# Attention's row shifts turned by VectorE in 32x32 blocks, and a fourth PSUM bank for the exponentials

## The chip, the cores and the metric

One core of one Trainium2 chip runs the whole kernel. The metric is the device time of one execution in microseconds (us), the median of several runs. A change of more than 0.5% (about 8 us) is what such a measurement can tell from none.

## What is computed

One layer of a hybrid network on x of 8 x 512 x 256, in fp32: causal attention with 16 heads of 16 channels, a convolution of three taps over its result that gives new queries, a second causal attention with the same k and v, a gated mixture of 8 experts, a distance attention, and the mixture again. The change touches only the causal attention, which runs twice:

```python
def _causal_attn(q, k, v):
    scale = 1.0 / math.sqrt(q.shape[-1])
    scores = jnp.einsum('bthd,bshd->bhts', q, k) * scale
    t = q.shape[1]
    mask = jnp.tril(jnp.ones((t, t), dtype=bool))
    scores = jnp.where(mask, scores, -jnp.inf)
    attn = jax.nn.softmax(scores, axis=-1)
    return jnp.einsum('bhts,bshd->bthd', attn, v)
...
ctx = _causal_attn(q, k, v)
...
q2 = conv_out.transpose(0, 2, 1).reshape(b, s, NUM_HEADS, HEAD_DIM)
ctx2 = _causal_attn(q2, k, v)
```

## The kernel before

The function `attention` (from L655) is called twice. The work is cut into 32 groups: one batch row and four of its 16 heads. Five engines run programs of their own, written out by hand, and meet on semaphores. There is no planner; the order on an engine is the order of its code. A loop of four groups to a turn of the loop holds the middle of each program, and the first and last groups are written out.

Softmax needs a maximum for each query before the exponentials. So a group's scores are made twice. First the scores with queries on the partitions (`max_scores`, L873), over which VectorE takes maxima in blocks of 128 keys (`maxima`, L804). From these `shift_down` (L809) makes the negated maximum of each query: a tile of 128 partitions by 16 columns (4 heads by 4 query blocks). This shift is turned into 16 rows of 128, and SyncE's queue copies the rows by DMA into an extra row of the q tile (`store_shifts`, L707). Later the scores are made again with keys on the partitions (`exp_scores`, L886); the row of ones in k and the shift row in q subtract the maximum inside the matmul. ScalarE then exponentiates a full bank (`exponentials`, L778), and TensorE multiplies by v (`weigh`, L915). The causal mask is added by two small matmuls of a unit (`hide`, L866).

A group is ten units, numbered 0 to 9. A unit is one PSUM bank of 128 x 512 scores for one pair of heads. TensorE's step for group i goes through u = 0 to 9 and makes, side by side, the exp scores of unit u of group i and the max scores of unit u of group i + 2. The two use different halves of the array's rows: for even u the exp scores use the lower 64 partitions (half 0) and the max scores the upper 64 (half 1), for odd u the other way round. Units stand in the order exp scores, max scores, then the masks of both. `weigh` for the group before runs after units 2, 5 and 8 (`WEIGH_AT`) and uses all rows of the array.

The PSUM has eight banks. The max scores rotate through banks 0 to 2 and the exp scores through banks 3 to 5, both by `bank_of(u)`: units 0 to 8 by u modulo 3, and unit 9 on the second bank of the three. Bank 6 collects `weigh`, bank 7 holds the turned shift. So the bank of unit 1 was last used by unit 9 of the step before, in both sets: before its exp scores TensorE waits for ScalarE to have read that unit, and before its max scores for VectorE to have reduced it.

The shift is turned by TensorE: ahead of unit 3 (`TURN_AT`) `turn_shift` multiplies the shift tile by the identity into bank 7 (L859), and VectorE's `shift_to_rows` copies the bank out (L815). In VectorE's program that copy stands between the maxima of unit 1 and of unit 2. ScalarE's program copies bank 6 out (`take_pv`, L773) between the exponentials of units 8 and 9.

```python
def bank_of(u):
    return u % 3 if u < UNITS - 1 else 1
...
max_bank, exp_bank, pv_bank = sh.psum[0:3], sh.psum[3:6], sh.psum[6]
shift_bank = sh.psum[7]
```

Of the kernel before, what the change touches and what calls it, by code (L numbers as in the profile page):

```python
# [451 lines left out]
UNITS = TILES * KINDS  # L452
RING = NG
WEIGH_AT = {2: (0,), 5: (1, 3), 8: (2,)}
TURN_AT = 3
BY_BATCH = (RING + 2, 5)
READY = {0: 6, 1: 8, 3: 8, 2: 10}
LATER = ((0, slice(0, P), slice(0, P)), (1, slice(TILE, P), slice(0, TILE)))
# [4 lines left out]
    return u % 3 if u < UNITS - 1 else 1  # L463


BANK_BEFORE = [max(u for u in range(UNITS) if bank_of(u) == bank) - UNITS for bank in range(3)]


def unit_before(u):

    return BANK_BEFORE[u] if u < 3 else max(n for n in range(u) if bank_of(n) == bank_of(u))


def max_tile(u):
# [19 lines left out]
    return weighed[bass.ds(NG * b, NG), :, 1, 0].rearrange("g h (n t) -> (g h) n t", t=H * S // P)  # L494


class HeadBuffers:


    def __init__(self, nc, ctx):  # L500
        sb = lambda n: ctx.enter_context(nc.sbuf_tensor(n, [P, PER_TILE, S], F32R))
        self.q, self.k = [sb(f"q{i}") for i in range(RING)], [sb(f"k{i}") for i in range(RING)]

        self.conv_w = ctx.enter_context(nc.sbuf_tensor("conv_w_raw", [P, KT, TAPS * D], F32))
        small = lambda n, s, d=F32: [ctx.enter_context(nc.sbuf_tensor(f"{n}{i}", s, d)) for i in range(2)]
        self.block_max, self.shift = small("block_max", [P, GH, TT * TT]), small("shift", [P, GH * TT])
        self.shift_rows = small("shift_rows", [GH * TT, P], F32R)


class HeadLoads:  # L510
# [139 lines left out]
def attention(nc, sh, name, heads, v_ones, after):  # L650
# [6 lines left out]
    with ExitStack() as ctx:  # L657
# [5 lines left out]
        block_max, shift, shift_rows = heads.block_max, heads.shift, heads.shift_rows  # L663
        raw = [sb(f"raw{i}", [P, S]) for i in two]
        v = [sb(f"v{i}", [P, TT, GH * 32]) for i in ring]
        max_bank, exp_bank, pv_bank = sh.psum[0:3], sh.psum[3:6], sh.psum[6]
        shift_bank = sh.psum[7]

        s_v = [sem(f"v{i}") for i in ring]
        s_fill = sem("fill")  # L670
        s_max_made, s_max_read = sem("max_made"), sem("max_read")
        s_shift, s_shift_turned, s_shift_rows = sem("shift"), sem("shift_turned"), sem("shift_rows")
# [28 lines left out]
        with nc.Block() as block:  # L701
            @block.sync
            def _(sp):
                def store_shifts(i, r):

                    sp.wait_ge(s_shift_rows, i + 1)
                    sp.dma_start(heads.place(q[r], ROWS, [[TILE * heads.ROW, TILES], [1, heads.ROW]]),  # L707
                                 shift_rows[r % 2][:, :].bitcast(F32)).then_inc(s_shifted[r], 16)
# [12 lines left out]
                heads.load(sp, 0, 3)  # L721
                heads.wait_stores(sp)
                load_v(0, 0)

                def step(i, r, turn):
                    if there(i, 3) and not is_first(i):
                        nr = (r + 3) % RING
                        sp.wait_ge(s_exp_made, UNITS * i)
                        heads.load(sp, turn + (r + 3) // RING, nr)
                    if there(i, 1):  # L730
                        store_shifts(i + 1, (r + 1) % RING)
                        if not is_first(i):
# [31 lines left out]
            def _(act):  # L764
# [10 lines left out]
                def exponentials(i, r, units):  # L775
                    for u in units:
                        act.wait_ge(s_exp_made, UNITS * i + u + 1)
                        act.activation(probs[r % 2][:, u, :], exp_bank[bank_of(u)][:, :], ACT.Exp,  # L778
                                       scale=SCALE).then_inc(s_exp_read, 1)

                def step(i, r, turn):
# [10 lines left out]
            def _(dve):  # L792
# [13 lines left out]
                def shift_down(i, r):  # L806

                    dve.wait_ge(s_max_read, UNITS * (i + 1))
                    dve.tensor_reduce(shift[r % 2][:, :].rearrange("p (h j i) -> p h i j", j=2, i=2),  # L809
                                      block_max[r % 2][:, :, :].rearrange("p h (i j c) -> p h i j c", i=2, j=2), AX.X,  # L810
                                      ALU.max, negate=True).then_inc(s_shift, 1)

                def shift_to_rows(i, r):
                    dve.wait_ge(s_shift_turned, i + 1)
                    dve.tensor_copy(shift_rows[r % 2][:, :], shift_bank[0:GH * TT, 0:P]).then_inc(s_shift_rows, 1)  # L815

                for j in range(2):
                    dve.memset(block_max[j][:, :, :], NEG).then_inc(s_fill, 1)
                dve.wait_ge(s_fill, 2)
                maxima(0, 0, range(UNITS))  # L820
                shift_down(0, 0)
                maxima(1, 1, [0, 1])
                shift_to_rows(0, 0)
                maxima(1, 1, range(2, UNITS))

                def step(i, r, turn):
                    far, near = there(i, 2), there(i, 1)
                    if near:
                        shift_down(i + 1, r + 1)
                    if far:  # L830
                        maxima(i + 2, r + 2, [0, 1])
                    if near:
                        shift_to_rows(i + 1, r + 1)
                    if far:
                        maxima(i + 2, r + 2, range(2, UNITS // 2))
                    if ends_batch(i, r, 2):
# [9 lines left out]
            def _(pe):  # L846
                pe.sem_inc(s_pv, 1)

                def wait_bank(s_read, i, u):

                    if not (is_first(i) and u < len(BANK_BEFORE)):
                        pe.wait_ge(s_read, UNITS * i + unit_before(u) + 1)

                def turn_shift(i, r):

                    pe.wait_ge(s_shift, i + 1)
                    if not is_first(i):
                        pe.wait_ge(s_shift_rows, i)
                    pe.transpose(shift_bank[0:GH * TT, 0:P], shift[r % 2][:, :], sh.ident[:, :]).then_inc(s_shift_turned, 1)  # L859

                def hide(bank, at, diagonal, masks, part, last):

# [4 lines left out]

                def max_scores(i, r, u, n):
                    if n == 0:
                        wait_bank(s_max_read, i, u)  # L870
# [9 lines left out]

                def exp_scores(i, r, u, n):
                    if n == 0:
                        wait_bank(s_exp_read, i, u)
                    at = TILE * exp_tile(u)
                    for h, kt, c, w in EXP_UNITS[u // TILES][n:n + 1]:
                        pe.matmul(exp_bank[bank_of(u)][:, c:c + w], k[r][at:at + ROWS + 1, h, kt * P:(kt + 1) * P],  # L886
                                  q[r][at:at + ROWS + 1, h, kt * P:S], start=(c == 0), stop=False, skip_group_check=True)

                def exp_hide(i, r, u, n):
                    mm = hide(exp_bank[bank_of(u)], TILE * exp_tile(u), EXP_DIAGONAL[u // TILES], sh.earlier, EARLIER[n], n == 1)  # L890
                    if n == 1:
                        mm.then_inc(s_exp_made, 1)

# [29 lines left out]
                    units(None, (0, 0, u))  # L923
                pe.wait_ge(s_loaded[1], 16 * heads.COUNT)
                for u in range(UNITS):
                    if u == TURN_AT:
                        turn_shift(0, 0)
                    units(None, (1, 1, u))

                def step(i, r, turn):  # L930
                    far, near, before = there(i, 2), there(i, 1), there(i, -1) and not is_first(i)
# [843 lines left out]
```

## Time and profile before

| what | value |
|---|---|
| median of 3 runs | 1562.03 us (1559.16 to 1564.96) |
| the profiled execution's own time | 1567.17 us |
| its span, first to last instruction | 1565.6 us |
| TensorE busy | 1387.1 us, 89% of the span |
| VectorE busy | 982.8 us, 63% |
| ScalarE busy | 766.8 us, 49% |
| GpSimd busy | 198.2 us, 13% |
| mean granted TensorE clock | 0.932 |

The profile names engines PE (TensorE matmuls), PEld (its weight loads), DVE (VectorE), ACT (ScalarE), POOL (GpSimd) and SP (SyncE; SPq is its DMA queue). A row of the timeline gives the start of a run of like instructions, the time they span, the engine, the line and what is written and read, with the number of instructions and, in brackets, how long the engine had been idle before and who released it. The granted clock is a share of full speed: 1.00 is 2.4 GHz, 0.50 is 1.2 GHz. The first attention lies at 114 to 410 us, the second at 500 to 793 us.

### The profile page before, as it was taken

How to read it: one execution, taken by the hardware profiler on the slowest of the kernel's cores; microseconds unless marked ns; L12 is line 12 of the kernel's file. 1: busy time of each engine (PE TensorE's matmuls, PEld its weight loads, DVE VectorE, ACT ScalarE, POOL GpSimd, SP SyncE). 2: the span in 40 equal slices, each digit the busy share in tenths (PEclk: the TensorE clock that was granted, in tenths of full speed). 3: DMA queues.
4: the chain of work that ended last, by engine and by line, in shares of the span. 5: the costliest groups of instructions: out<-in, count | busy, mean ns of one | idle time of the engine just before them, and what ended most of it. 6: DMA issues, size and time to landing. Idle time of an engine off the chain costs nothing. (4 is left out here: it accounts for less than half of the span.)

```text
span 1565.6 us, 31549 instructions
## 1 busy us (share of the span) xinstructions
PE 1387.1 (89%) x10596; PEld 1029.5 (66%) x10596; DVE 982.8 (63%) x1895; ACT 766.8 (49%) x1267; POOL 198.2 (13%) x224
## 2 busy tenths in 40 slices
PE   5969999999698999999945779999799999689998
PEld 4756666666376666666534558888587778468886
DVE  5757777778223777777727855565656666454444
ACT  2323767677321566767722235555443443245554
POOL 4100000000121000000026320000122221200000
PEclk9985999999799699999976889999899999789999
DMA  8994676766277466666543100000000000000000
GB/s 285 378 376 118 155 162 152 162 151 139 94 287 253 104 164 153 154 159 153 127 149 109 38 28 1 1 0 1 4 0 1 1 0 1 1 10 19 27 27 27
DMA packets 103077, 163.06 MB, mean 104 GB/s; under 512 B 10784, under 2 KB 53408, under 8 KB 101728
## 3 DMA queue, kind: packets, MB, share of 16 engines
q1 hardware_dynamic: 102112, 161.28, 36.4%
q0 software_dynamic: 896, 0.92, 0.2%
q8 instruction: 36, 0.59, 0.2%
q14 instruction: 33, 0.27, 0.1%
HBM read 94.01 MB, written 67.63 MB: 103 GB/s over the span
## 5 line engine op out<-in xcount | busy, mean ns | idle before, releaser
L778 ACT ACTIVATE attn_probs<-bank 128x512 f32<-128x512 f32 x640 | 347.7, 597 | 213.6 <-PE bank L866 210.8
L804 DVE TENSOR_REDUCE block_max<-bank 128x4 f32<-128x512 f32 x640 | 407.5, 679 | 61.2 <-PE bank L866 60.5
L873 PE MATMUL bank<-k,q 48*128 48x512 f32 (+3 forms) x1024 | 314.9, 401 | 19.5 <-PEq L278 12.9
L886 PE MATMUL bank<-q,k 49*128 49x512 f32 (+3 forms) x1024 | 305.8, 374 | 15.8 <-ACT attn_probs L778 14.6
L1372 PE MATMUL bank<-xt_sb,ffn_w 128*128 128x512 f32 (+1 forms) x1024 | 287.7, 403 | 6.4 <-POOL rounded L1256 6.4
L1278 ACT ACTIVATE spare<-bank,ffn_bias_e,ffn_share 128x512 f32<-128x512 f32 x256 | 199.1, 780 | 190.7 <-PE bank L1372 165.5
L1316 DVE TENSOR_TENSOR spare<-spare 128x512 f32<-128x512 f32 x224 | 154.3, 691 | 176.4 <-ACT spare L1278 176.4
L1372 PEld LDWEIGHTS bank<-xt_sb,ffn_w 128*128 128x128 f32 x1024 | 195.1, 193 | 51.7 <-POOL rounded L1256 6.6
L886 PEld LDWEIGHTS bank<-q,k 49*128 49x128 f32 x1024 | 164.8, 193 | 76.3 <-ACT attn_probs L778 60.7
L866 PE MATMUL bank<-later,pick 64*128 64x128 bf16 (+2 forms) x1280 | 203.6, 244 | 0.0
L866 PE MATMUL bank<-earlier,pick 64*128 64x128 bf16 (+2 forms) x1280 | 196.6, 238 | 0.0
L873 PEld LDWEIGHTS bank<-k,q 48*128 48x128 f32 x1024 | 171.8, 199 | 26.6 <-issue 17.0
L915 PE MATMUL bank<-attn_probs,attn_v 128*32 128x512 f32 (+3 forms) x2048 | 180.3, 449 | 0.7 <-issue 0.7
L1372 PE MATMUL bank<-xt_sb,rounded 128*128 128x512 f32 (+1 forms) x512 | 162.3, 399 | 0.0
L1372 PEld LDWEIGHTS bank<-xt_sb,rounded 128*128 128x128 f32 x512 | 98.1, 192 | 22.0
L866 PEld LDWEIGHTS bank<-later,pick 64*128 64x128 bf16 x1280 | 75.3, 100 | 21.0 <-issue 3.8
L1023 PE MATMUL bank<-rounded 128*128 128x512 f32 x288 | 70.7, 405 | 17.5 <-PEq L701 12.6
L866 PEld LDWEIGHTS bank<-earlier,pick 64*128 64x128 bf16 x1280 | 72.5, 98 | 16.0 <-issue 1.5
L915 PEld LDWEIGHTS bank<-attn_probs,attn_v 128*32 128x32 f32 x2048 | 47.8, 109 | 51.9 <-issue 34.8
L1023 PEld LDWEIGHTS bank<-rounded 128*128 128x128 f32 x288 | 55.2, 194 | 33.0 <-issue 19.7
L1504 ACT ACTIVATE spare<-spare,dist_k_norm 128x512 f32<-128x512 f32 x32 | 23.0, 717 | 91.4 <-DVE spare L1575 91.4
L752 POOL DMA_DIRECT2D attn_sums<-weighed x14 | 7.7, 550 | 435.1 <-DMA weighed<-attn_raw 435.1
(148 smaller groups left out, 1614.5 us busy)
## 6 DMA issues: line engine op xcount, KB each, us to landing
k<-k_parts SPq DMA_DIRECT2D x128, 192.0 KB, 3.6
q<-q_parts SPq DMA_DIRECT2D x128, 192.0 KB, 4.3
attn_v<-v_ones SPq DMA_DIRECT2D x64, 256.0 KB, 3.7
weighed<-attn_raw SPq DMA_DIRECT2D x64, 256.0 KB, 2.0
q_parts<-qkv_out_parts SPq DMA_DIRECT2D x16, 512.0 KB, 5.9
k_parts<-qkv_out_parts SPq DMA_DIRECT2D x16, 512.0 KB, 5.3
v_ones<-qkv_v SPq DMA_DIRECT2D x8, 1024.0 KB, 7.0
spare<-weighed SPq DMA_DIRECT2D x32, 256.0 KB
```

Source lines behind the costliest of these rows:

```text
L752: pool.dma_start(sums[:, :], sums_of(sh.weighed, turn - 1)).then_inc(s_sums, 16)
L778: act.activation(probs[r % 2][:, u, :], exp_bank[bank_of(u)][:, :], ACT.Exp, scale=SCALE).then_inc(s_exp_read, 1)
L804: dve.tensor_reduce(out, blocks, AX.X, ALU.max).then_inc(s_max_read, 1)
L866: return pe.matmul(out, sh.pick[at:at + TILE, half, :], mask, start=False, stop=last, skip_group_check=True)
L873: pe.matmul(max_bank[bank_of(u)][:, c:c + w], q[r][at:at + ROWS, h, qt * P:(qt + 1) * P], k[r][at:at + ROWS, h, 0:w], start=(c == 0), stop ...
L886: pe.matmul(exp_bank[bank_of(u)][:, c:c + w], k[r][at:at + ROWS + 1, h, kt * P:(kt + 1) * P], q[r][at:at + ROWS + 1, h, kt * P:S], start=( ...
L915: mm = pe.matmul(pv_bank[32 * h:32 * (h + 1), kt * P:S], v[r][:, kt, 32 * h:32 * (h + 1)], probs[r % 2][:, u, c:c + S - kt * P], start=(kt ...
L1023: mm = pe.matmul(out.banks[u][:, :], wp[wi][:, k, at:at + P], c[p][xi][k][:, t:t + S], start=(t == 0 and i == 0 and k == 0), stop=(t == TA ...
L1278: act.activation((acc[p][m] if e == 0 else relu[m])[:, :], unit_bank[(KT * e + m) % 4][:, :], ACT.Relu, scale=share[:, e:e + 1], bias=bias ...
L1316: dve.tensor_tensor(acc[p][m][:, :], acc[p][m][:, :], relu[m][:, :], ALU.add).then_inc(s_acc, 1)
L1372: mm = pe.matmul(unit_bank[u % 4][:, :], wp[wi][:, k, e, m * P:(m + 1) * P], sh.xt[:, xi, k, bass.ds(S * b, S)], start=(i == 0 and k == 0) ...
L1504: act.activation(probs[:, t, :], probs[:, t, :], ACT.Exp, bias=k_norm[p][:, t:t + 1]).then_inc(s_kernel, 1)
```

## The change

The 128 x 16 shift tile becomes 128 x 32, its upper 16 columns zeroed once. VectorE turns it itself with four transposes of 32 x 32 (a `STREAM_TRANSPOSE` each), which write side by side into a tile of 32 rows by 128 in SBUF; the DMA takes the first 16 rows. The four stand directly behind `shift_down`, and the first waits for it. TensorE's `turn_shift` and VectorE's copy out of PSUM are gone, and with them bank 7's use: the exponentials now rotate through four banks (3 to 6), counted on over the groups, and `weigh` moves to bank 7. The max scores keep their three banks and their order. The row tile is plain fp32 where it was rounded to fp32r.

```diff
-TURN_AT = 3
+EXP_BANKS = 4
+def exp_bank_of(r, u):
+    return (UNITS * r + u) % EXP_BANKS
+SQUARE = 32
...
-        self.block_max, self.shift = small("block_max", [P, GH, TT * TT]), small("shift", [P, GH * TT])
-        self.shift_rows = small("shift_rows", [GH * TT, P], F32R)
+        self.block_max, self.shift = small("block_max", [P, GH, TT * TT]), small("shift", [P, SQUARE])
+        self.shift_rows = small("shift_rows", [SQUARE, P])
...
-        max_bank, exp_bank, pv_bank = sh.psum[0:3], sh.psum[3:6], sh.psum[6]
-        shift_bank = sh.psum[7]
+        max_bank, exp_bank, pv_bank = sh.psum[0:3], sh.psum[3:3 + EXP_BANKS], sh.psum[7]
...
                 def shift_to_rows(i, r):
-                    dve.wait_ge(s_shift_turned, i + 1)
-                    dve.tensor_copy(shift_rows[r % 2][:, :], shift_bank[0:GH * TT, 0:P]).then_inc(s_shift_rows, 1)
+                    dve.wait_ge(s_shift, i + 1)
+                    for a in range(0, P, SQUARE):
+                        ins = dve.transpose(shift_rows[r % 2][:, a:a + SQUARE], shift[r % 2][a:a + SQUARE, :])
+                    ins.then_inc(s_shift_rows, 1)
...
                     if near:
                         shift_down(i + 1, r + 1)
-                    if far:
-                        maxima(i + 2, r + 2, [0, 1])
-                    if near:
                         shift_to_rows(i + 1, r + 1)
                     if far:
-                        maxima(i + 2, r + 2, range(2, UNITS // 2))
+                        maxima(i + 2, r + 2, range(UNITS // 2))
...
-                def turn_shift(i, r):
-                    pe.wait_ge(s_shift, i + 1)
-                    if not is_first(i):
-                        pe.wait_ge(s_shift_rows, i)
-                    pe.transpose(shift_bank[0:GH * TT, 0:P], shift[r % 2][:, :], sh.ident[:, :]).then_inc(s_shift_turned, 1)
+                def wait_exp_bank(i, u):
+                    if not (is_first(i) and u < EXP_BANKS):
+                        pe.wait_ge(s_exp_read, UNITS * i + u - EXP_BANKS + 1)
...
-                        if u == TURN_AT and near:
-                            turn_shift(i + 1, r + 1)
```

VectorE's order from one group's last maxima to the next group's, before:

```order
L804 TENSOR_REDUCE block_max<-bank 128x2x2 [waits attn1_max_made] x2
L809 TENSOR_REDUCE shift<-block_max 128x4x2x2 [waits attn1_max_read]
L804 TENSOR_REDUCE block_max<-bank 128x4 [waits attn1_max_made] x2
L815 CAST shift_rows<-bank 16x128 [waits attn1_shift_turned]
L804 TENSOR_REDUCE block_max<-bank 128x4 [waits attn1_max_made] x6
```

and of the change:

```order
L811 TENSOR_REDUCE block_max<-bank 128x2x2 [waits attn1_max_made] x2
L816 TENSOR_REDUCE shift<-block_max 128x4x2x2 [waits attn1_max_read]
L823 STREAM_TRANSPOSE shift_rows<-shift 32x32 [waits attn1_shift]
L823 STREAM_TRANSPOSE shift_rows<-shift 32x32 x3
L811 TENSOR_REDUCE block_max<-bank 128x4 [waits attn1_max_made] x8
```

One copy behind the maxima of units 0 and 1 becomes four transposes ahead of them, and VectorE no longer waits for TensorE inside a group for anything but scores.

TensorE's order at units 1 to 3 of a step, before (bank numbers kept; q1 and k1 are this group's, q3 and k3 those of the group two ahead):

```order
L886 MATMUL bank4<-q1,k1 128x512 [waits attn1_exp_read]
L873 MATMUL bank1<-k3,q3 128x512 [waits attn1_max_read]
...
L886 MATMUL bank5<-q1,k1 128x384 [waits attn1_exp_read]
...
L915 MATMUL bank6<-attn1_probs0,attn1_v0 32x512 [waits attn1_exp_read,attn1_raw,attn1_v0]
L915 MATMUL bank6<-attn1_probs0,attn1_v0 32x512 x3
L859 MATMUL bank7<-ident,shift0 16x128 [waits attn1_shift_rows,attn1_shift]
L886 MATMUL bank3<-q1,k1 128x384 [waits attn1_exp_read]
```

and of the change, at the same place of the next step:

```order
L890 MATMUL bank4<-q2,k2 128x512 [waits attn1_exp_read]
L877 MATMUL bank1<-k0,q0 128x512 [waits attn1_max_read]
...
L890 MATMUL bank5<-q2,k2 128x384 [waits attn1_exp_read]
...
L919 MATMUL bank7<-attn1_probs1,attn1_v1 32x512 [waits attn1_exp_read]
L919 MATMUL bank7<-attn1_probs1,attn1_v1 32x512 x3
L890 MATMUL bank6<-q2,k2 128x384 [waits attn1_exp_read]
```

The turn of the shift is gone from between `weigh` and unit 3. The exp scores of unit 1 now wait for a unit four back instead of unit 9 of the step before; the max scores of unit 1 stand behind them on bank 1 as they did.

## Rows read from the trace of the kernel before

**Rows 1.** Windows in both attentions: us, each engine's busy time and count, clock, DMA share, GB/s.

```profile
160.00:390.00 230.00, 223.71 (x2833) 141.46 (x2827) 182.92 (x330) 160.88 (x298) 7.23 (x13) 1.00 0.67 154
...
540.00:775.00 235.00, 228.58 (x2896) 144.75 (x2896) 186.62 (x337) 163.82 (x302) 7.02 (x13) 1.00 0.65 154
```

**Rows 2.** TensorE's timeline, 300 to 313 us, one turn of the groups.

```profile
300.47 0.28 PE L859 MATMUL bank<-ident,shift 128*16 128x128 f32 x1
...
305.42 0.38 PE L873 MATMUL bank<-k,q 48*128 48x256 f32 x1
...
305.92 0.47 PE L886 MATMUL bank<-q,k 49*128 49x512 f32 x1
...
306.78 0.50 PE L886 MATMUL bank<-q,k 49*128 49x512 f32 x1 [0.29 <-ACT attn_probs L778]
306.98 0.49 PE L873 MATMUL bank<-k,q 48*128 48x512 f32 x1
...
308.00 1.06 PE L915 MATMUL bank<-attn_probs,attn_v 128*32 128x512 f32 x8
309.00 0.28 PE L859 MATMUL bank<-ident,shift 128*16 128x128 f32 x1
309.20 0.44 PE L886 MATMUL bank<-q,k 49*128 49x384 f32 x1
...
310.14 0.19 PE L866 MATMUL bank<-earlier,pick 64*128 64x64 bf16 x1
310.24 0.49 PE L873 MATMUL bank<-k,q 48*128 48x512 f32 x1
```

**Rows 3.** VectorE's timeline, 300 to 313 us.

```profile
306.24 0.69 DVE L804 TENSOR_REDUCE block_max<-bank 128x4 f32<-128x512 f32 x1 [0.27 <-PE bank L866]
306.96 0.22 DVE L809 TENSOR_REDUCE shift<-block_max 128x16 f32<-128x64 f32 x1
...
309.31 0.28 DVE L815 CAST shift_rows<-bank 16x128 fp32r<-16x128 f32 x1 [0.90 <-PE bank L859]
309.52 2.46 DVE L804 TENSOR_REDUCE block_max<-bank 128x4 f32<-128x512 f32 x4
```

**Rows 4.** Timeline of all engines, 322.5 to 326.5 us: a step behind the loop's branch.

```profile
322.49 0.38 PE L873 MATMUL bank<-k,q 48*128 48x256 f32 x1
...
323.24 0.49 PE L886 MATMUL bank<-q,k 49*128 49x512 f32 x1
...
324.05 0.49 PE L873 MATMUL bank<-k,q 48*128 48x512 f32 x1
```

**Rows 5.** Waits, 155 to 392 us: total us, times, longest.

```profile
PE bank L886 <- ACT attn_probs L778: 5.9, 20, 0.3
```

**Rows 6.** Line L859's instructions, whole span and 150 to 412 us: durations ns min/median/max.

```profile
L859 PE MATMUL bank<-ident,shift x64: 276/277/383, 123.8 to 778.6; 128*16 128x128 f32 x64
L859 PE MATMUL bank<-ident,shift x29: 276/277/277, 155.4 to 393.7; 128*16 128x128 f32 x29
```

**Rows 7.** TensorE's timeline, 143 to 158 us, at the low clock.

```profile
144.22 0.38 PE L859 MATMUL bank<-ident,shift 128*16 128x128 f32 x1
144.53 0.69 PE L886 MATMUL bank<-q,k 49*128 49x384 f32 x1
```

**Rows 8.** TensorE's timeline, 774 to 800 us: the last two groups, without max scores.

```profile
776.95 0.51 PE L886 MATMUL bank<-q,k 49*128 49x512 f32 x3 [0.29 <-ACT attn_probs L778]
...
784.09 0.51 PE L886 MATMUL bank<-q,k 49*128 49x512 f32 x3 [0.79 <-ACT attn_probs L778]
```

**Rows 9.** Small VectorE instructions: timelines near 114 and near 1297 us.

```profile
113.91 0.19 DVE L818 MEMSET block_max<- 128x64 f32 x2 [7.25 <-PEq L278]
...
1297.41 0.18 DVE L1068 COPY gates_sb<-bank 128x32 f32 x1
1297.50 0.42 DVE L180 BATCH_NORM_STATS2 dist_ln_stats<-x_res 128x6 f32 x1
```

**Rows 10.** DMA issue of the shift rows on SyncE's queue, 303 to 313 us.

```profile
309.92 0.59 SPq L707 DMA_DIRECT2D q<-shift_rows  x1
```

More of the change, by code:

```diff
@@ L671, in attention @@
         s_max_made, s_max_read = sem("max_made"), sem("max_read")
-        s_shift, s_shift_turned, s_shift_rows = sem("shift"), sem("shift_turned"), sem("shift_rows")
+        s_shift, s_shift_rows = sem("shift"), sem("shift_rows")
         s_shifted = [sem(f"shifted{i}") for i in ring]
@@ L707, in store_shifts @@
                     sp.dma_start(heads.place(q[r], ROWS, [[TILE * heads.ROW, TILES], [1, heads.ROW]]),
-                                 shift_rows[r % 2][:, :].bitcast(F32)).then_inc(s_shifted[r], 16)
+                                 shift_rows[r % 2][0:GH * TT, :]).then_inc(s_shifted[r], 16)
                 def load_v(b, r):
@@ L777, in exponentials @@
                         act.wait_ge(s_exp_made, UNITS * i + u + 1)
-                        act.activation(probs[r % 2][:, u, :], exp_bank[bank_of(u)][:, :], ACT.Exp,
+                        act.activation(probs[r % 2][:, u, :], exp_bank[exp_bank_of(r, u)][:, :], ACT.Exp,
                                        scale=SCALE).then_inc(s_exp_read, 1)
@@ L808, in shift_down @@
                     dve.wait_ge(s_max_read, UNITS * (i + 1))
-                    dve.tensor_reduce(shift[r % 2][:, :].rearrange("p (h j i) -> p h i j", j=2, i=2),
+                    dve.tensor_reduce(shift[r % 2][:, 0:GH * TT].rearrange("p (h j i) -> p h i j", j=2, i=2),
                                       block_max[r % 2][:, :, :].rearrange("p h (i j c) -> p h i j c", i=2, j=2), AX.X,
@@ L813, in shift_to_rows @@
                 def shift_to_rows(i, r):
-                    dve.wait_ge(s_shift_turned, i + 1)
-                    dve.tensor_copy(shift_rows[r % 2][:, :], shift_bank[0:GH * TT, 0:P]).then_inc(s_shift_rows, 1)
+                    dve.wait_ge(s_shift, i + 1)
+                    for a in range(0, P, SQUARE):
+                        ins = dve.transpose(shift_rows[r % 2][:, a:a + SQUARE], shift[r % 2][a:a + SQUARE, :])
+                    ins.then_inc(s_shift_rows, 1)
                 for j in range(2):
                     dve.memset(block_max[j][:, :, :], NEG).then_inc(s_fill, 1)
-                dve.wait_ge(s_fill, 2)
+                    dve.memset(shift[j][:, GH * TT:SQUARE], 0.0).then_inc(s_fill, 1)
+                dve.wait_ge(s_fill, 4)
                 maxima(0, 0, range(UNITS))
                 shift_down(0, 0)
-                maxima(1, 1, [0, 1])
                 shift_to_rows(0, 0)
-                maxima(1, 1, range(2, UNITS))
+                maxima(1, 1, range(UNITS))
                 def step(i, r, turn):
@@ L847, in _, with wait_max_bank @@
                 pe.sem_inc(s_pv, 1)
-                def wait_bank(s_read, i, u):
+                def wait_max_bank(i, u):
                     if not (is_first(i) and u < len(BANK_BEFORE)):
-                        pe.wait_ge(s_read, UNITS * i + unit_before(u) + 1)
-                def turn_shift(i, r):
-                    pe.wait_ge(s_shift, i + 1)
-                    if not is_first(i):
-                        pe.wait_ge(s_shift_rows, i)
-                    pe.transpose(shift_bank[0:GH * TT, 0:P], shift[r % 2][:, :], sh.ident[:, :]).then_inc(s_shift_turned, 1)
+                        pe.wait_ge(s_max_read, UNITS * i + unit_before(u) + 1)
+                def wait_exp_bank(i, u):
+                    if not (is_first(i) and u < EXP_BANKS):
+                        pe.wait_ge(s_exp_read, UNITS * i + u - EXP_BANKS + 1)
                 def hide(bank, at, diagonal, masks, part, last):
@@ L869, in max_scores @@
                     if n == 0:
-                        wait_bank(s_max_read, i, u)
+                        wait_max_bank(i, u)
                     at = TILE * max_tile(u)
@@ L882, in exp_scores @@
                     if n == 0:
-                        wait_bank(s_exp_read, i, u)
+                        wait_exp_bank(i, u)
                     at = TILE * exp_tile(u)
                     for h, kt, c, w in EXP_UNITS[u // TILES][n:n + 1]:
-                        pe.matmul(exp_bank[bank_of(u)][:, c:c + w], k[r][at:at + ROWS + 1, h, kt * P:(kt + 1) * P],
+                        pe.matmul(exp_bank[exp_bank_of(r, u)][:, c:c + w], k[r][at:at + ROWS + 1, h, kt * P:(kt + 1) * P],
                                   q[r][at:at + ROWS + 1, h, kt * P:S], start=(c == 0), stop=False, skip_group_check=True)
                 def exp_hide(i, r, u, n):
-                    mm = hide(exp_bank[bank_of(u)], TILE * exp_tile(u), EXP_DIAGONAL[u // TILES], sh.earlier, EARLIER[n], n == 1)
+                    mm = hide(exp_bank[exp_bank_of(r, u)], TILE * exp_tile(u), EXP_DIAGONAL[u // TILES], sh.earlier, EARLIER[n], n == 1)
                     if n == 1:
@@ L925, in _ @@
                 for u in range(UNITS):
-                    if u == TURN_AT:
-                        turn_shift(0, 0)
                     units(None, (1, 1, u))
                 def step(i, r, turn):
-                    far, near, before = there(i, 2), there(i, 1), there(i, -1) and not is_first(i)
+                    far, before = there(i, 2), there(i, -1) and not is_first(i)
                     pr = (r - 1) % RING
```

## The prediction

> **What bounds the kernel now.** I read the windows first: in both attentions TensorE is busy for 97% of the time at full clock, VectorE for 80% and ScalarE for 70% [rows 1]. So the change must be judged by what it does to TensorE's turn, one group of ten units. The timeline gives that turn: from one L859 at 300.47 to the next at 309.00 it is 8.53 us [rows 2], and 29 of them stand in each attention at this pace [rows 6].
>
> Next I ask which events set the turn. From the L873 of unit 1 (306.98) over the weighing that starts at 308.00 and on to unit 9, TensorE's halves run without a hole but for one small place, at unit 5, below. Between unit 9 and unit 1 there is a hole, and two waits stand there. The exp scores of unit 1 start at 306.78, after 0.29 us idle, released by ScalarE; the max scores behind them on the other half start at 306.98 [rows 2]. VectorE reads unit 9's max scores from 306.24 to 306.93, and 0.05 us later L873 starts [rows 3, 2]. So the **second** wait, on VectorE, ends last. It holds the lower half of the array, which also has to do unit 2's exp scores before the weighing can start.
>
> That it rules is also seen in the step behind the loop's branch: there unit 0 starts late, at 323.24, 0.75 us behind unit 9 at 322.49 where the usual turn has 305.92 - 305.42 = 0.50, and yet L873 of unit 1 starts 324.05 - 322.49 = 1.56 us behind unit 9, the same as 306.98 - 305.42 = 1.56 [rows 4, 2]. The stretch from unit 9 to unit 1's max scores has a fixed length, set by scores, VectorE's read and the release.
>
> **The change, part by part.**
>
> *TensorE's turn of the shift goes.* L859 starts at 309.00 and the next matmul at 309.20, so it takes 0.20 us of the queue, though it lasts 0.28 [rows 2]. At the low clock it takes 144.53 - 144.22 = 0.31 us [rows 7]. There are 64, of which 29 in the first attention run at full clock; the second attention's are taken as the same, so 58 and 6 [rows 6]. Nothing else covers this time, since the weighing before it uses all rows of the array. Gain 58 x 0.20 = 11.6 and 6 x 0.31 = 1.9 us.
>
> *VectorE's copy and its wait go, the order changes.* Before, VectorE stood idle 0.90 us for L859, copied, and reduced unit 2 only from 309.52 [rows 3]. TensorE's max scores of unit 5 reuse that bank: their half was free when the mask of 64 columns from 310.14 had passed (64 columns at 2.4 GHz are 0.03 us, so 310.17), but they start at 310.24 [rows 2], which is 0.05 us behind the end of the reduction (309.52 + 0.67). This is the hole of 0.07 us. The weighing behind unit 5 waits for this half. With unit 2 reduced earlier the hole closes: 28 steps of each attention at full clock have max scores, 56 x 0.07 = 3.9 us.
>
> *Four transposes are added on VectorE.* They wait for L809's result, 306.96 + 0.22 + 0.05 = 307.23. Call the distance between two of them t. Unit 0 then starts at 307.23 + 4t; its bank is free at 307.23 + 4t + 0.69 + 0.05 = 307.97 + 4t, and unit 2's, two starts of (2.46 - 0.69) / 3 = 0.59 us later and read in 0.67, at 309.14 + 4t [rows 3]. TensorE wants the first at 309.00 (unit 3) and the second at 310.17 - 0.20 = 309.97 (unit 5). So they are hidden up to t = 0.21 us. No row shows such a transpose. The nearest below are two memsets of 64 columns, 0.08 us apart (0.19 in all, 0.11 each); a copy of 32 columns lasts 0.18 and its follower starts 0.09 later; the nearest above is the copy they replace, 0.28 if nothing of it overlaps [rows 9, 3]. I take the copy of 32 columns, the same size, plus 32 columns more to fill a square before it can be read out, at about 1 ns a column (0.69 us for 512 in rows 3 less 0.18 for 32): **t = 0.12 us**. Unit 2 is then free at 309.62, 0.35 us ahead of its use. The cost is nothing, covered by VectorE's idle 0.90 us; with t = 0.28 it is 310.26 and the whole gain of a turn is gone.
>
> The trace has no price for small transposes; the Trainium skill has a rule against them. VectorE: DVE Perf Modes (section on the TRN2 errata) says that instructions reading SBUF pay a fixed latency each, and it confirms (N + 151) cycles at 0.96 GHz for an fp32 addition. As an estimate from that page a call on 32 columns is 191 ns, and four without overlap 0.76 us: unit 2 would be free at 309.90, still ahead of 309.97. By it the sum stays the same and the slack falls from 0.35 to 0.07 us.
>
> *The shift's rows are ready earlier*, about 307.7 in place of 309.6, but SyncE issues their DMA at 309.92, behind the loads of q [rows 10], and they are needed at the next unit 0, past 314. No gain, no cost. The two added memsets stand at the start, where VectorE has been idle for 7.25 us and waits for the first scores [rows 9].
>
> *The fourth exp bank.* It takes away the wait on ScalarE at unit 1, seen 20 times with 5.9 us in the first attention [rows 5]. But the max scores behind still start at 306.98: the exp scores run in the other half, which gets ahead and then waits in the same queue. So in the 56 full turns I cost it at **nothing**; what is late next is VectorE's read of unit 9. It does gain where no max scores run, in the last two groups of each attention: 0.29 and 0.79 us of idle time [rows 8], 2 x 1.08 = 2.2 us.
>
> *Sum:* 11.6 + 1.9 + 3.9 + 2.2 = **19.6 us**, a turn of 8.26 instead of 8.53. The profiled execution took 1567.17 us, 5 us above the median; it would take 1547.6. Against the median of 1562.03 this gives **1542.4 us**. Nothing outside the attentions changes, and the stages behind move up as they are.
>
> **The rivals.**
>
> *The exp bank was the wait that counted.* For it: the trace names ScalarE at this hole and never VectorE. Then each full turn gains the idle 0.29 too: 56 x 0.29 = 16 us more, 1526 us. Against it: L873's 0.05 us behind VectorE's read, and the constant 1.56 us. Chance 0.10.
>
> *The transposes eat the gain.* With t from 0.21 to 0.28 VectorE frees unit 2 later than 309.97 and the turn loses between 0 and 0.27 us: from 1542 to 1562 - (1.9 + 0.4 + 2.2) = 1557 us. For it: a transpose may cost as a copy that does not overlap. Against it: VectorE's small instructions in rows 9 overlap. Chance 0.13, a third of it within 0.5% of the old time.
>
> *VectorE becomes the bound, and it is slower.* The place is the wait of unit 5's max scores on unit 2's bank, the price 4 x 56 = 224 us for each microsecond of t beyond 0.28. With t = 0.40 unit 2 is free at 310.74, 0.50 later than now: 28 us, less 4.5 kept elsewhere, about 1586 us. It decides from t = 0.28 + 4.5/224 = 0.30 on. For it: four instructions replace one and their cost is in no row, and they write across blocks of partitions, which nothing in the trace does. Against it: no VectorE instruction of so few columns lasts over 0.22 us here. Chance 0.05.
>
> *Something else holds the turn.* The loads come with the turns, 154 GB/s in both attentions [rows 1]; if they or the issue of instructions set the pace, the time saved returns as a wait at unit 0, and only the ends gain: 1558 us or so. Against it: no wait of a full turn names a DMA. Chance 0.04.
>
> **How the numbers follow.** My forecast has 0.68, between 1536 and 1549 (the terms in the loop 15% either way and the 3 us by which the runs differ). The range of 8 in 10 reaches from 1533, most of the way to the exp-bank case, to 1555, over most of the case of dear transposes: 1533 to 1555. A measurement can tell 0.5%, 8 us, from no change. Faster by more: 0.68 + 0.10 + 0.08 = 0.86. Within: 0.05 + 0.04 = 0.09. Slower: 0.05.
>
> **What would show it.** No TensorE matmul stands between the weighing and unit 3, and the distance from one weighing of 512 columns to the next is 8.26 us. Four transposes last under 0.2 us each and start 0.12 apart. TensorE's wait on ScalarE at unit 1 is gone, and in its place stands one on VectorE of about the same length; L873 of unit 1 still starts 1.56 us behind unit 9. If that distance shrinks, the first rival is right; if the waits on VectorE at units 3 and 5 grow, the second or third.

## The result, and the profile after

The changed kernel takes 1543.88 us, the median of 4 runs (1540.06 to 1551.76), against 1561.78 us of the kernel before in the same comparison. The medians lie 17.9 us apart. The ratio is 0.9891, with a 95% interval of 0.9847 to 0.9935, which is 17 us with an interval from 10 to 24 us, all of it beyond the 0.5% that can be told from no change.

The profiled execution took 1540.06 us, 27.1 us less than the one profiled before. How much of it lies in the attentions is read from the timelines: from the first max scores to the start of the last weighing it was 407.29 - 114.01 = 293.3 us in the first attention and 790.58 - 500.82 = 289.8 in the second, and is 396.07 - 113.75 = 282.3 and 767.15 - 488.06 = 279.1. That is **21.6 us** in the two. The other 5.5 us lie outside these two stretches, and the runs of either kernel differ by as much.

The page after, first parts. TensorE has 64 matmuls fewer, VectorE 196 instructions more and 36 us more busy time:

```profile
span 1538.5 us, 31611 instructions
PE 1367.0 (89%) x10532; PEld 1010.5 (66%) x10532; DVE 1018.8 (66%) x2091; ACT 765.4 (50%) x1267; POOL 198.0 (13%) x224
PEclk9985999999898799999968789999899999789999
```

TensorE's timeline after, 300 to 313 us, the rows that answer to [rows 2]:

```profile
302.64 1.06 PE L919 MATMUL bank<-attn_probs,attn_v 128*32 128x512 f32 x8
303.64 0.44 PE L890 MATMUL bank<-q,k 49*128 49x384 f32 x1
...
304.57 0.19 PE L870 MATMUL bank<-earlier,pick 64*128 64x64 bf16 x1
304.60 0.48 PE L877 MATMUL bank<-k,q 48*128 48x512 f32 x1
...
308.30 0.38 PE L877 MATMUL bank<-k,q 48*128 48x256 f32 x1
...
309.20 0.47 PE L890 MATMUL bank<-q,k 49*128 49x512 f32 x1
309.86 0.50 PE L877 MATMUL bank<-k,q 48*128 48x512 f32 x1 [0.19 <-DVE block_max L811]
...
310.89 1.07 PE L919 MATMUL bank<-attn_probs,attn_v 128*32 128x512 f32 x8
```

Read it against the rows before. The turn is 310.89 - 302.64 = 8.25 us, from 8.53. Behind the weighing the next matmul starts 1.00 us later without an L859 in between. The max scores of unit 5 (304.60) start 0.03 us behind the mask of their half (304.57), where it was 0.10: the hole is closed. The exp scores of unit 1 start at 309.20, directly behind unit 0; but the max scores behind them wait for VectorE and start 309.86 - 308.30 = 1.56 us behind unit 9, exactly as before.

VectorE's timeline after, 300 to 313 us, answering to [rows 3]:

```profile
309.12 0.69 DVE L811 TENSOR_REDUCE block_max<-bank 128x4 f32<-128x512 f32 x1 [0.28 <-PE bank L870]
309.84 0.22 DVE L816 TENSOR_REDUCE shift<-block_max 128x16 f32<-128x64 f32 x1
310.10 0.84 DVE L823 STREAM_TRANSPOSE shift_rows<-shift 32x32 f32<-32x32 f32 x4
310.88 2.54 DVE L811 TENSOR_REDUCE block_max<-bank 128x4 f32<-128x512 f32 x4
```

Four transposes take 0.78 us up to the next reduction, with no wait of 0.90 us in front. Each lasts 0.20 us; the four take 0.84, so their starts lie (0.84 - 0.20) / 3 = 0.21 us apart, and they do not overlap. The reduction behind them starts 0.06 us before the last one ends.

How much room is left in front of unit 5 can be read too. The reduction of unit 2 starts at 312.04 and ends at 312.71, so with the 0.05 us that a release takes here its bank is free at 312.76, and TensorE uses it at

```profile
312.82 0.19 PE L870 MATMUL bank<-earlier,pick 64*128 64x64 bf16 x1
312.85 0.48 PE L877 MATMUL bank<-k,q 48*128 48x512 f32 x1
```

which is 0.03 us behind the mask and 0.09 us behind the release. Unit 0's bank, wanted by unit 3 at 310.89 + 1.00 = 311.89, is free at 310.88 + 0.64 + 0.05 = 311.57, 0.3 us ahead. The waits after, 155 to 385 us, answering to [rows 5]: the one on ScalarE is gone from TensorE's matmuls, and one on VectorE, which had no row before, stands in its place, nearly as often and a third shorter:

```profile
PE bank L877 <- DVE block_max L811: 3.7, 19, 0.3
```

### The profile page after: what moved, and what is told of

It reads as the page before. It is cut to its first block and busy times, and to the rows that moved or that the text cites. A ratio compares the mean times of both kernels' runs of the same rounds, so it can differ in the third digit from the quotient of the medians.

```text
span 1538.5 us, 31611 instructions
## 1 busy us (share of the span) xinstructions
PE 1367.0 (89%) x10532; PEld 1010.5 (66%) x10532; DVE 1018.8 (66%) x2091; ACT 765.4 (50%) x1267; POOL 198.0 (13%) x224
## 5 line engine op out<-in xcount | busy, mean ns | idle before, releaser
L890 PE MATMUL bank<-q,k 49*128 49x512 f32 (+3 forms) x1024 | 299.1, 372 | 2.3 <-issue 0.9
L1372 PEld LDWEIGHTS bank<-xt_sb,rounded 128*128 128x128 f32 x512 | 97.9, 191 | 21.6
```

What stands on the lines that cost most here:

```text
L890: pe.matmul(exp_bank[exp_bank_of(r, u)][:, c:c + w], k[r][at:at + ROWS + 1, h, kt * P:(kt + 1) * P], q[r][at:at + ROWS + 1, h, kt * P:S], ...
L1372: mm = pe.matmul(unit_bank[u % 4][:, :], wp[wi][:, k, e, m * P:(m + 1) * P], sh.xt[:, xi, k, bass.ds(S * b, S)], start=(i == 0 and k == 0) ...
```

## The experiments

Each kernel was timed alternately with the kernel before. The turn is read from the timeline, as the distance of the weighings of 512 columns.

### 1. Three exp banks again

```diff
-EXP_BANKS = 4
+EXP_BANKS = 3
 def exp_bank_of(r, u):
-    return (UNITS * r + u) % EXP_BANKS
+    return bank_of(u)
```

(the wait of `exp_scores` back to `unit_before(u)`; one bank unused)

> The changed kernel, but with the exponentials on three banks again, in the old order; one PSUM bank lies unused. My theory: the max scores of unit 1 wait for VectorE's read of unit 9 and hold the turn, so the turn stays 8.25 us as in the changed kernel, the wait on ScalarE at unit 1 comes back (about 0.2 us idle), and only the last two groups of each attention lose: 2 us in all, ratio to the kernel before 0.989 to 0.991. Rival (the fourth bank is what paid): the turn grows to 8.4 us or more, the time by 9 us or more, ratio 0.995 or above.

Measured 1545.35 us, ratio 0.9883 (0.9858 to 0.9908), turn 8.25 us. TensorE's timeline, 300 to 318 us:

```profile
309.66 0.49 PE L890 MATMUL bank<-q,k 49*128 49x512 f32 x1 [0.29 <-ACT attn_probs L785]
310.89 1.06 PE L919 MATMUL bank<-attn_probs,attn_v 128*32 128x512 f32 x8
```

The wait on ScalarE is back, at its full length of 0.29 us, and the turn is the same to a hundredth. So the fourth bank is worth nothing in a full turn. At the ends the trace shows it: the last two distances between weighings of the first attention are 7.64 and 6.93 us with three banks, 7.15 and 5.95 with four, 1.5 us less. The time of the whole cannot tell these 3 us of two attentions.

### 2. The same, with TensorE's turn put back

```diff
                     for u in range(UNITS):
+                        if u == 3 and there(i, 1):
+                            pe.transpose(sh.psum[6][0:GH * TT, 0:P], sh.ident[:, 0:GH * TT], sh.ident[:, :])
                         units((i, r, u), (i + 2, fr, u) if far else None)
```

> The same with three exp banks, and a TensorE transpose of the old shape (identity by identity, into the unused bank, read by nobody) ahead of unit 3. My theory: the transpose costs the queue 0.20 us a turn because nothing covers it, so the turn is 8.45 us and the time 13 us above that of the kernel with three exp banks alone (58 x 0.20 + 6 x 0.31 = 13.5). Rival (it hides beside other matmuls or the saved time came from VectorE's order): the turn stays 8.25 to 8.3 us, time within 4 us of the other.

Measured 1558.47 us, ratio 0.9975 (0.9958 to 0.9992): 13.1 us above experiment 1. The matmul put back waits for nothing and nobody reads it. The turn is 8.45 us:

```profile
305.26 1.07 PE L919 MATMUL bank<-attn_probs,attn_v 128*32 128x512 f32 x8
306.26 0.28 PE L942 MATMUL bank<-ident 128*16 128x128 f32 x1
...
313.71 1.06 PE L919 MATMUL bank<-attn_probs,attn_v 128*32 128x512 f32 x8
```

One matmul of 0.28 us adds 0.20 us to every turn. Most of the change's gain is this.

### 3. Four max banks instead of four exp banks

```diff
-        max_bank, exp_bank, pv_bank = sh.psum[0:3], sh.psum[3:3 + EXP_BANKS], sh.psum[7]
+        max_bank, exp_bank, pv_bank = sh.psum[0:4], sh.psum[4:7], sh.psum[7]
...
+def max_bank_of(r, u):
+    return (UNITS * r + u) % MAX_BANKS
...
-                    if not (is_first(i) and u < len(BANK_BEFORE)):
-                        pe.wait_ge(s_max_read, UNITS * i + unit_before(u) + 1)
+                    if not (is_first(i) and u < MAX_BANKS):
+                        pe.wait_ge(s_max_read, UNITS * i + u - MAX_BANKS + 1)
```

> The changed kernel with the spare bank given to the max scores instead: four max banks in rotation, three exp banks in the old order. My theory: VectorE's read of unit 9 no longer holds unit 1; next comes ScalarE's read of unit 9, which ends 0.20 us sooner, so the max scores of unit 1 start 1.36 us behind unit 9 instead of 1.56. Turn 8.05 us, 56 x 0.20 = 11 us less than the changed kernel, 2 us more at the ends: about 1535 us, ratio 0.981 to 0.985. Rival (the hole at unit 1 is not what holds the turn, or ScalarE's wait costs what VectorE's did): turn 8.2 to 8.3 us, ratio 0.989 or above.

Measured 1530.82 us, ratio 0.9797 (0.9769 to 0.9826), a little below the range that I had given. TensorE's timeline, 300 to 313 us:

```profile
302.23 0.38 PE L882 MATMUL bank<-k,q 48*128 48x256 f32 x1
...
303.59 0.50 PE L895 MATMUL bank<-q,k 49*128 49x512 f32 x1 [0.30 <-ACT attn_probs L790]
303.67 0.49 PE L882 MATMUL bank<-k,q 48*128 48x512 f32 x1
...
304.69 1.06 PE L924 MATMUL bank<-attn_probs,attn_v 128*32 128x512 f32 x8
```

The same spare bank in the other set is worth 13 us more than in the changed kernel; the trace has 276.4 us for the first attention where the changed kernel's has 282.3. That the wait on VectorE held the turn is shown with this: freed of it, unit 1 falls back on the wait on ScalarE, and its exp scores start 1.36 us behind unit 9, as I had worked out. But the turn is 8.12 us and not 8.05, because the max scores start 0.08 us behind the exp scores (303.67), 1.44 us behind unit 9. From there to the weighing it is 1.02 us, as it was before (308.00 - 306.98), so this half still ends last. Why the max scores follow only after 0.08 us no run shows.

The turn is the smaller part of the 13 us. The 28 full turns of an attention give 28 x 0.12 = 3.4 us, some turns of 8.2 to 8.6 us take a part of that back, and the last two groups are as slow as in experiment 1, which costs 1.5 us. The larger part lies ahead of the first turn, where TensorE makes the max scores of two groups alone. VectorE's timeline there, of the changed kernel and then of experiment 3:

```profile
114.80 1.89 DVE L811 TENSOR_REDUCE block_max<-bank 128x4 f32<-128x512 f32 x3 [0.91 <-PE bank L870]
116.89 1.89 DVE L811 TENSOR_REDUCE block_max<-bank 128x4 f32<-128x512 f32 x3 [0.21 <-PE bank L870]
119.00 1.89 DVE L811 TENSOR_REDUCE block_max<-bank 128x4 f32<-128x512 f32 x3 [0.21 <-PE bank L870]
```

```profile
115.13 6.07 DVE L816 TENSOR_REDUCE block_max<-bank 128x4 f32<-128x512 f32 x10 [0.91 <-PE bank L875]
```

With three banks TensorE and VectorE wait for each other after every third unit; with four VectorE reads all ten units without a pause. From the first max scores to the first weighing of 512 columns it is 141.86 - 113.75 = 28.1 us in the changed kernel and 138.26 - 114.09 = 24.2 us here, and 28.1 against 23.8 us in the second attention: 8 us of the 11.5 us by which the traces of the two attentions differ.

### 4. Four max banks, and unit 9's exp scores on the third exp bank

```diff
 def bank_of(u):
-    return u % 3 if u < UNITS - 1 else 1
+    return u % 3 if u < UNITS - 1 else 2
```

> The same with four max banks, and the exp scores of unit 9 on the third exp bank instead of the second, so that unit 1 waits for unit 7 and unit 2 for unit 9. My theory: unit 9 then waits for ScalarE's read of unit 8, about 0.18 us later than now, but unit 1 starts right behind unit 0, and unit 2 waits for ScalarE only a few hundredths. Turn 7.8 to 7.9 us, about 22 us less than the changed kernel: 1517 to 1527 us, ratio 0.972 to 0.978. Rival (the wait only moves to units 9 and 2, with the same sum): turn 8.0 us or more, ratio no lower than that of the kernel with four max banks.

Measured 1530.82 us, ratio 0.9789 (0.9759 to 0.9818), the same as experiment 3. Most turns are 8.00 us, but in both attentions about every fourth is 8.3 us or more; experiment 3 has such turns of 8.2 to 8.6 us too, in the second attention only three. I had expected 7.8 to 7.9 and 22 us; my theory was wrong, the rival's condition of a turn of 8.0 us or more came, and the gain over experiment 3 is nothing that the time can tell. Part of the miss is a wait moved, as the rival said: unit 9 starts 0.77 us behind its weighing instead of 0.57, on ScalarE's read of unit 8. The rest is in the long turns.

### 5. Eight transposes

```diff
-                    for a in range(0, P, SQUARE):
-                        ins = dve.transpose(shift_rows[r % 2][:, a:a + SQUARE], shift[r % 2][a:a + SQUARE, :])
+                    for a in range(0, 2 * P, SQUARE):
+                        ins = dve.transpose(shift_rows[r % 2][:, a:a + SQUARE], shift[r % 2][a % P:a % P + SQUARE, :])
```

(the row tile is twice as wide, and the DMA still takes its first 128 columns)

> The changed kernel with eight transposes a group instead of four; the second four write the same squares once more beside the first, and nobody reads them. In the changed kernel four take 0.78 us up to the start of the next reduction, and by its trace unit 2's bank comes free within 0.01 us of its use. My theory: the slack is used up, so 0.78 us more of VectorE delays unit 3 by 0.5 us and unit 5 by 0.77 us in all; turn about 9.0 us, 56 x 0.77 = 43 us more than the changed kernel: 1580 to 1592 us, ratio 1.011 to 1.020. Rival (VectorE has idle time elsewhere in the turn that takes it): turn below 8.5 us, ratio below 1.

Measured 1590.05 us, ratio 1.0170 (1.0146 to 1.0195); turn 9.03 us. VectorE's timeline, 305 to 308 us:

```profile
306.04 1.70 DVE L823 STREAM_TRANSPOSE shift_rows<-shift 32x32 f32<-32x32 f32 x8
307.67 2.43 DVE L811 TENSOR_REDUCE block_max<-bank 128x4 f32<-128x512 f32 x4
```

Up to the next reduction eight take 307.67 - 306.04 = 1.63 us, 0.85 more than four, and the turn grows by 0.78, so 0.07 us of the 0.85 was still hidden. That agrees with the 0.09 us read above in front of unit 5; the text of what I expected has 0.01 there, which was misread. TensorE's max scores of units 3 and 5 now start as soon as the banks are free:

```profile
308.36 0.32 PE L877 MATMUL bank<-k,q 48*128 48x128 f32 x1
309.55 0.49 PE L877 MATMUL bank<-k,q 48*128 48x512 f32 x1
```

Unit 3 comes 308.36 - (306.83 + 1.00) = 0.53 us late (the weighing starts at 306.83), because 0.3 us in front of it had been free. So the first four transposes used the slack up to 0.07 to 0.09 us, though VectorE is busy for only 89% of the time (200.4 of 225 us) in the changed kernel. This is the third rival of the prediction, made with eight transposes: it exists, at its place and its price.

### 6. The transposes behind unit 2

```diff
                         shift_down(i + 1, r + 1)
+                        if not far:
+                            shift_to_rows(i + 1, r + 1)
+                    if far:
+                        maxima(i + 2, r + 2, range(3))
                         shift_to_rows(i + 1, r + 1)
-                    if far:
-                        maxima(i + 2, r + 2, range(UNITS // 2))
+                        maxima(i + 2, r + 2, range(3, UNITS // 2))
```

> The changed kernel with the four transposes behind the maxima of unit 2 instead of ahead of unit 0. My theory: units 0 to 2 are read 0.78 us sooner, but in the changed kernel they were in time already, so the turn stays 8.24 to 8.25 us and the time the same, ratio 0.987 to 0.991. Rival (the transposes already cost some of the gain where they stand): turn 8.2 us or less, 3 us or more below the changed kernel. Other rival (units 3 to 5 come late now): turn above 8.3 us.

Measured 1540.59 us, ratio 0.9863 (0.9842 to 0.9885), turn 8.24 to 8.25 us. Where they stand in the change, the four transposes cost the turn nothing. Whether there would be room for more of them in this later place was not run.

### 7. The kernel before, its copy behind unit 2

```diff
-                        maxima(i + 2, r + 2, [0, 1])
+                        maxima(i + 2, r + 2, [0, 1, 2])
...
-                        maxima(i + 2, r + 2, range(2, UNITS // 2))
+                        maxima(i + 2, r + 2, range(3, UNITS // 2))
```

> The kernel before, with VectorE's copy of the turned shift behind the maxima of unit 2 instead of ahead of them. TensorE's turn of the shift and the three exp banks stay. My theory: this alone closes the hole at unit 5, so the turn falls from 8.53 to 8.46 us and the time by 3 to 4 us, ratio 0.997 to 0.998. Rival (the hole at unit 5 has another cause): turn 8.53 us, ratio 1.000.

Measured 1556.06 us, ratio 0.9959 (0.9943 to 0.9975), turn 8.44 to 8.45 us: 0.09 off the turn of 8.53, where I had 0.07. The order of two VectorE instructions is a part of the gain of its own, and together with the 0.20 of experiment 2 it is, to a hundredth, the whole step of the turn from 8.53 to 8.25.

### 8. Experiment 4, TensorE's loop written out

```diff
-                each_group(pe, step)
+                for i in range(GROUPS):
+                    step(i, i % RING, i // RING)
```

> The kernel with four max banks and unit 9 on the third exp bank, TensorE's program of both attentions written out for all 32 groups instead of a loop of four. That kernel's turn is 8.00 us, but every fourth turn is 8.26 to 8.4 us. My theory: the long turns are TensorE's branch back, whose 0.27 us the wait on VectorE used to cover; written out, all turns are 8.00 us and the time falls by 14 x 0.3 = 4 us, to about 1527 us, ratio 0.974 to 0.979. Rival (the longer program costs instruction loading): waits at the sequencer appear in the attentions, time the same or more.

Measured 1527.39 us, ratio 0.9781 (0.9757 to 0.9805). The usual turn is 7.88 us, not 8.00, which I had not expected, and long turns of up to 9.0 us remain, at irregular places. TensorE's timeline, 300 to 322 us:

```profile
307.54 0.47 PE L895 MATMUL bank<-q,k 49*128 49x512 f32 x1 [0.85 <-issue]
```

The page has 75 instruction transfers on queue q8 where it had 36. The longer program may stall on its own loading, as the rival said, but this is not shown: in the trace such a transfer starts about every 10 us all through both attentions, while most turns are 7.88 us. What the edit does show is that turns of over 8.2 us no longer come as every fourth, so that pattern of experiment 4 goes with TensorE's loop. The time is 3.4 us less, within the intervals of both.

### 9 and 10. The shift rows stored ahead of the loads

```diff
+                    if there(i, 1):
+                        store_shifts(i + 1, (r + 1) % RING)
                     if there(i, 3) and not is_first(i):
                         nr = (r + 3) % RING
                         sp.wait_ge(s_exp_made, UNITS * i)
                         heads.load(sp, turn + (r + 3) // RING, nr)
                     if there(i, 1):
-                        store_shifts(i + 1, (r + 1) % RING)
```

on experiment 4 (9) and on experiment 8 (10). In experiment 4 some long turns carried the mark of a wait for the shift rows:

```profile
343.11 0.49 PE L895 MATMUL bank<-q,k 49*128 49x512 f32 x1 [0.42 <-DMA q<-shift_rows]
```

> The kernel with four max banks and unit 9 on the third exp bank (loop of four groups, turn 8.00 us, every fourth up to 8.65), with SyncE's queue issuing the DMA of the shift rows ahead of the four loads of q and k of the step instead of behind them. VectorE has the rows ready before the loads are issued, and in that kernel TensorE waits 0.2 to 0.4 us for them at unit 0 in some turns. My theory: those waits were the queueing behind 768 KB of loads; they vanish, the long turns shrink to 8.2 or less, and the time falls by 2 to 4 us, to 1526 to 1529 us, ratio 0.976 to 0.978. Rival (the long turns are the branch of TensorE's loop and no DMA): turns and time as they were, ratio 0.979. Other rival (the loads, now later, are waited for): waits on q and k loads grow, time above 1531 us.

> Both together: TensorE's program written out for all groups, and the shift rows stored ahead of the loads. Written out alone it was 1527.4 us with a turn of 7.88 us and some turns of 8.6 to 9.0. My theory: the waits on the shift rows (2.8 us in the first attention) vanish, those on instruction issue stay; about 1522 to 1525 us, ratio 0.974 to 0.977. Rival (the long turns come from the instruction loading alone): 1527 us, ratio 0.978.

Measured 1601.20 us, ratio 1.0256 (1.0232 to 1.0280), and 1611.11 us, ratio 1.0313 (1.0294 to 1.0331): my theory was wrong, and the third outcome named for experiment 9 came. The theory rested on the rows being ready before the loads are issued, and they are not: in experiment 4 the transposes of this step run from 335.78 to 336.62, and the first load is issued at 335.66. Unit 0 of a step and SyncE's queue behind it, of experiment 4 and then of experiment 9:

```profile
334.50 0.48 PE L895 MATMUL bank<-q,k 49*128 49x512 f32 x1
335.66 1.39 SPq L554 DMA_DIRECT2D k<-k_parts  x2
337.14 1.22 SPq L554 DMA_DIRECT2D q<-q_parts  x2
338.47 0.59 SPq L719 DMA_DIRECT2D q<-shift_rows  x1
```

```profile
308.26 0.49 PE L896 MATMUL bank<-q,k 49*128 49x512 f32 x1 [1.18 <-DMA q<-q_parts]
309.04 0.60 SPq L719 DMA_DIRECT2D q<-shift_rows  x1
309.93 1.38 SPq L554 DMA_DIRECT2D k<-k_parts  x2
311.40 1.22 SPq L554 DMA_DIRECT2D q<-q_parts  x2
```

In experiment 4 the first load of k is issued 335.66 - 334.50 = 1.16 us behind unit 0 of its step, in the four steps before 0.5 to 1.15. The loads fill the buffer of the group that just finished and are wanted at the next unit 0, one turn of 8 us later. The last load of q is issued at about 337.8, and loads of q land a median of 4.3 us after issue. In the four steps before, it lands 0.3 to 0.9 us ahead of the next unit 0; in this one at 342.64, where unit 0 was due at 334.50 + 8.00 = 342.50. So there is less than 1 us to spare.

In experiment 9 the loads stand behind the store, which waits for the rows. Here they are issued 309.93 - 308.26 = 1.67 us behind a unit 0 that had itself waited 1.18 us, so 2.85 us behind the moment at which TensorE was ready for it. That is 1.7 us or more later than in experiment 4, well over the room that there was, and the turns of experiment 9 are mostly 9.4 to 9.8 us. The waits of experiment 9, 160 to 390 us, and its window:

```profile
PE bank L896 <- issue: 8.6, 6, 1.5
PE bank L896 <- DMA q<-q_parts: 8.0, 8, 1.5
```

```profile
160.00:390.00 230.00, 210.00 (x2509) 128.76 (x2506) 179.57 (x369) 143.82 (x266) 6.70 (x12) 0.92 0.61 140
```

Experiment 4 has one such wait of 1.1 us on q's loads there, and a granted clock of 1.00. So the loads that come late are shown as one cause. Two things are not explained by it: the waits that the trace calls issue, which are as long in total, and the granted clock of 0.92 in this window, which makes the rest slower as well; that it fell because of the idle time is likely but was not tested.

## Why the prediction was right

**The sum.** 19.6 us were forecast and 1542.4 us; the median came out at 1543.88, in the range of 1533 to 1555, and the trace has 21.6 us in the attentions. By parts, the full turns give about 16 us (28 turns in each, 8.53 to 8.55 us before and 8.25 after), where 58 x 0.20 + 3.9 = 15.5 were forecast; the rest is at the ends.

**TensorE's turn of the shift** was priced at 0.20 us a turn from the start of the next matmul, not at its duration of 0.28. Experiment 2 gives 8.45 - 8.25 = 0.20 and 13.1 us of time, where 58 x 0.20 + 6 x 0.31 is 13.5.

**The hole at unit 5** was found from one pair of rows. Experiment 7 has 0.09 us a turn instead of 0.07, 56 x 0.09 = 5.0 us instead of 3.9; its time fell by 0.41% (0.25% to 0.57%), about 6 us, more than the 3 to 4 expected, though the interval reaches down to 4.

**The transposes** were the term with no row, and its size was wrong: a distance of 0.12 us was forecast and 0.21 measured, because they last 0.20 us and do not overlap; the copy whose follower starts 0.09 us behind it was the wrong neighbour. That is the very bound, 0.21, up to which they were to be hidden. They stayed hidden because the formula counted four such distances, 0.84 us or more, while the reduction starts 0.14 us behind the last transpose, so that the four took 0.78: by the prediction's sum unit 2's bank was to be free at 309.14 + 0.78 = 309.92, against a use at 309.97, and the trace after has 0.09 us between the two. So the cost of nothing was right with 0.09 us to spare where 0.35 had been worked out, and that is in part luck. Experiment 5 shows how near it was, and experiment 6 that nothing was lost. The estimate from the Trainium skill's page VectorE: DVE Perf Modes (section on the TRN2 errata), 191 ns a call and 0.76 us for four, was much the nearer: the trace has 0.20 us a call and 0.78. "Covered by VectorE's idle 0.90 us" was true, but it should have said that nearly all of it would be used.

**The fourth exp bank** was costed at nothing in a full turn against what the trace names, a wait on ScalarE. Experiment 1 shows it is nothing, and experiment 3 that the wait behind it, which the waits of before do not name, is worth 0.12 us a turn. At the ends it gives 1.5 us an attention by experiment 1 where 1.1 was forecast. There unit 9 starts sooner too, 0.57 us behind its weighing instead of 0.78, and unit 1 starts beside unit 0 instead of behind it; the idle time in [rows 8] has only what is left when both halves are empty.

**The rivals.** The exp-bank rival falls by experiment 1. The dear transposes came near: 0.09 us more for the four and the gain would have begun to shrink. The slower rival was to decide from 0.30 us each; at 0.21 it did not, and experiment 5 made it with eight. That the loads would hold the turn did not come true at 8.25 us, and nearly did at 8.00.

**What stays open.** Why the written-out program's usual turn is 0.12 us shorter, what the long turns of experiments 3, 4 and 8 are made of in each case, what the waits called issue in experiment 9 are, and why its granted clock fell. A version that issues the loads from a second queue was not tried.

## What to carry to other kernels

When two waits stand one behind the other on an in-order engine, the trace names the first; look at which event the work behind it starts on, and give the spare buffer to that one. Here the bank that was freed is worth nothing in a full turn for the exponentials, and another 13 us for the maxima, most of it outside the full turns, where the two groups of max scores are made alone. So look at the start and the end of a loop as well as at its turn. The fastest kernels of this study are experiment 8 (1527.4 us) and, with only the banks changed, experiment 3 (1530.8 us); the times do not tell the two apart.

Price a removed instruction by the start of its successor, and an added one by the slack in front of its first reader, worked out to the hundredth; the share of time that its engine is busy says little about that slack.

As a turn gets shorter, transfers that must fit in one turn come due. Before moving a DMA forward in a queue, see when what it waits for is ready, and how much time is left for the ones that it passes.

## What the hardware showed that was not expected

Transposes of 32 x 32 fp32 on VectorE last 0.20 us (256 of them, 199 to 204 ns) and follow each other in 0.21 us, without overlap, while reductions of 0.67 to 0.69 us from PSUM follow each other in 0.60, which is an overlap of 0.07 to 0.09 us. It is not that small instructions never overlap: the reduction behind the last transpose starts 0.06 us before its end. What makes the difference no run here shows.

```profile
L823 DVE STREAM_TRANSPOSE shift_rows<-shift x256: 199/200/204, 122.6 to 756.3; 32x32 f32<-32x32 f32 x128
```
